# Mamba loop with the states inside the channel halves, one scan for 1024 positions, and GpSimd multiplying one half of every second step by C

**Profile.** One profiled execution on the slowest core, in us unless ns is written; L12 is line 12 of the kernel. 1 busy time (PEld: TensorE's weight loads), 2 busy tenths in 40 slices (PEclk: granted clock), 3 DMA queues, 4 the chain that ended last, 5 costly groups with the idle time before them and its releaser, 6 DMA issues. The chain is left out here.

```text
span 1997.6 us, 24488 instructions
## 1 busy us (share of the span) xinstructions
PE 1500.7 (75%) x7819; PEld 797.2 (40%) x7820; DVE 1231.3 (62%) x2045; ACT 832.7 (42%) x1278; POOL 607.4 (30%) x422
## 2 busy tenths in 40 slices
PE   7636666726666769999754888888888888883994
PEld 6212222402222435555532555545555555553442
DVE  2799999689999645555346555555555555522221
ACT  2644343354434234445351555555555555441110
POOL 1376664068666020000023222222222322203003
PEclk7869999869999889999865999999999999996997
DMA  1112220012221010000045454444445445205001
GB/s 49 37 65 74 73 74 21 13 58 84 74 73 53 0 25 1 1 1 1 5 150 172 132 164 134 152 153 142 133 152 158 139 134 162 90 1 185 19 29 50
DMA packets 147177, 161.62 MB, mean 81 GB/s; under 512 B 14623, under 2 KB 123973, under 8 KB 146976
## 3 DMA queue, kind: packets, MB, share of 16 engines
q1 hardware_dynamic: 145456, 157.03, 25.1%
q0 software_dynamic: 1648, 3.68, 0.7%
HBM read 116.23 MB, written 43.81 MB: 80 GB/s over the span
## 5 line engine op out<-in xcount | busy, mean ns | idle before, releaser
L1568 ACT ACTIVATE l_probT<-ps 128x1024 f32<-128x1024 f32 x256 | 261.9, 1023 | 264.2 <-PE ps L1467 263.8
L391 POOL TENSOR_TENSOR m_flat<-m_du,m_brow 128x1024 f32<-128x1024 f32 x128 | 306.1, 2396 | 133.2 <-DVE m_hs L623 118.5
L463 PE MATMUL ps<-m_work,ident 128*128 128x512 f32 x512 | 256.4, 624 | 113.1 <-DVE m_work L634 113.1
L534 ACT ACTIVATE ps<-m_delta,m_rate 128x512 f32<-128x512 f32 x256 | 176.9, 692 | 266.0 <-DVE m_hs L623 266.0
L1603 DVE TENSOR_REDUCE l_seen<-ps 128x1 f32<-128x128 f32 (+2 forms) x192 | 119.8, 624 | 212.2 <-PE ps L1438 212.2
L1384 POOL TENSOR_TENSOR l_band<-l_band,l_rel 128x1024 f32<-128x1024 f32 x32 | 61.2, 1912 | 470.9 <-DMA l_band<-rel_rows 470.9
L1467 PE MATMUL ps<-ident,l_band 128*128 128x128 f32 x1408 | 203.2, 278 | 0.0
L1467 PEld LDWEIGHTS ps<-ident,l_band 128*128 128x128 f32 x1408 | 195.0, 194 | 18.5 <-issue 2.1
L463 PEld LDWEIGHTS ps<-m_work,ident 128*128 128x128 f32 x512 | 88.5, 192 | 255.9 <-DVE m_work L634 164.4
L1605 DVE TENSOR_REDUCE l_seen<-ps 128x1 f32<-128x768 f32 (+2 forms) x192 | 118.5, 617 | 87.1 <-PE ps L1438 87.1
L1438 PE MATMUL ps<-l_kl,l_qs 75*128 75x512 bf16 (+3 forms) x384 | 110.7, 343 | 78.2 <-DVE l_seen L1609 52.1
(11 more groups left out here) (262 smaller groups left out, 2265.5 us busy)
## 6 DMA issues: line engine op xcount, KB each, us to landing
rel_rows<-l_rel SPq DMA_DIRECT2D x32, 1028.0 KB, 5.9
m_brow<-b_rows SPq DMA_DIRECT2D x64, 512.0 KB, 3.7
l_band<-rel_rows SPq DMA_DIRECT2D x32, 1024.0 KB, 5.7
l_band<-rel_rows SPq DMA_DIRECT2D x32, 512.0 KB, 7.0
qk_parts<-p_part SPq DMA_DIRECT2D x9, 512.0 KB, 2.7
l_qb<-qk_parts SPq DMA_DIRECT2D x96, 48.0 KB
l_qs<-qk_parts SPq DMA_DIRECT2D x96, 48.0 KB
l_kl<-qk_parts SPq DMA_DIRECT2D x96, 48.0 KB
```

The costliest lines, as they stand in the source:

```text
L391: pool.tensor_tensor(drive[:, g % RING, :], du[:, m, b * SEQ:(b + 1) * SEQ], brow[:, i % RING, :], ALU.mult)\
L463: mm = pe.matmul(ps[:, 2 * m + c, :], T["ident"][:, :], prod[:, g % RING, c * CH:(c + 1) * CH], start=False, stop=False, skip_group_check= ...
L534: act.activation(ps[:, DEC + c, :], delta[:, m, chunk(2 * b + c)], ACT.Exp, scale=rate[:, m, n:n + 1])\
L1568: act.activation(probT[:, t % NPB, :].rearrange("p (c t) -> p c t", t=CH), ps[:, bank:bank + 2, :], ACT.Exp)\
```

**Starting point.**

| what | before |
|---|---|
| median of three runs | 1996.63 us (1989.68 to 2004.4) |
| the profiled execution's own time | 1999.33 us |
| its span | 1997.6 us |
| busy: TensorE, VectorE, ScalarE, GpSimd | 1500.7, 1231.3, 832.7, 607.4 us |
| 421 to 667 us (246.0 us), inside the second layer: VectorE, GpSimd, TensorE, ScalarE busy | 245.47, 164.07, 145.64, 99.38 us |
| VectorE scans, both kinds, 128 each | 163.0 and 152.9 us busy |
| VectorE products with C, 128 | 152.7 us busy |
| GpSimd products with B, 128 | 306.1 us busy, 133.2 us idle before them |

**Task.**

```python
def mamba(x):                                   # one of two layers; ED = 256, 16 states, 1024 positions
    xn = x * rsqrt(mean(x * x) + EPS) * norm_w
    xc, z = split(xn @ Win.T)                   # 256 channels each
    xc = silu(conv4(xc) + conv_b)
    dt, Bm, Cm = split(xc @ Wx.T)               # 64, 16, 16
    delta = softplus(dt @ Wdt.T + bdt)
    deltaA = exp(delta[..., None] * -exp(A_log))
    BX = (delta * xc)[..., None] * Bm
    hs[t] = deltaA[t] * hs[t - 1] + BX[t]       # along the 1024 positions
    y = einsum('bldn,bln->bld', hs, Cm) + Dp * xc
    return (y * silu(z)) @ Wout.T
```

**Patch.** The order of the steps becomes batch, channel half, state, so two banks hold one sum at a time, and two pairs of banks hold decays. A decay and a scan cover 1024 positions in one instruction. Every step loads its own row of B and spreads its own row of C (before, once for two steps). In odd steps VectorE multiplies only positions 0 to 511 by C; ScalarE copies the second bank of C to SBUF, GpSimd multiplies positions 512 to 1023, and TensorE adds that half one step later. The gating by silu(z) is now done after each of the four sums of a layer, at steps 16, 32, 48 and at the end.

```diff
@@ shared
+        chalf = sb("chalf", [P, 2, CH])
...
-            i, m = divmod(g, NH2)
-            b, n = divmod(i, NS)
-            return b, n, m, i
+            u, n = divmod(g, NS)
+            b, m = divmod(u, NH2)
+            return b, n, m
+        def decay_pair(g):
+            return 2 + 2 * (g % 2)
@@ sync: 64 loads of a row a layer, not 32
+            for g in range(G):
+                b, n, m = place(g)
+                r = g % RING
...
+                if g >= RING:
+                    sp.wait_ge(drive_ready, g - RING + 1)
                 sp.dma_start(brow[:, r, :], b_dram[b, n:n + 1, :].broadcast_to([P, SEQ])).then_inc(row_loaded[r], 16)
@@ gpsimd
+            def weigh_half(g):
+                pool.wait_ge(c_copied, g // 2 + 1)
+                pool.wait_ge(scanned, g + 1)
+                if g >= RING:
+                    pool.wait_ge(y_summed, g - RING + 1)
+                pool.tensor_tensor(prod[:, g % RING, CH:SEQ], hs[:, g % 3, CH:SEQ], chalf[:, g // 2 % 2, :], ALU.mult)\
+                    .then_inc(pool_multiplied, 1)
...
+                if g > RING and g % 2 == 0:
+                    weigh_half(g - RING - 1)
+                pool.wait_ge(row_loaded[g % RING], 16 * (g // RING + 1))
                 if g < RING:
                     pool.wait_ge(delta_ready, g + 1)
                 else:
-                    pool.wait_ge(scanned, 2 * (g - RING) + 2)
+                    pool.wait_ge(scanned, g - RING + 1)
...
+            for g in range(G - RING - 1, G, 2):
+                weigh_half(g)
@@ tensor
+            def add_half(g, c):
+                return pe.matmul(ps[:, c, :], T["ident"][:, :], prod[:, g % RING, c * CH:(c + 1) * CH],
+                                 start=False, stop=False, skip_group_check=True)
+            def late_half(g):
+                pe.wait_ge(pool_multiplied, g // 2 + 1)
+                add_half(g, 1).then_inc(y_summed, 1)
...
                 pe.wait_ge(multiplied, g + 1)
-                if m == NH2 - 1 and i + 1 < NROW:
-                    spread_c(i + 1)
+                if g % 2:
+                    pe.wait_ge(c_copied, g // 2 + 1)
+                if g + 1 < G:
+                    spread_c(g + 1)
+                if g and g % 2 == 0:
+                    late_half(g - 1)
+                if g and n == 0:
+                    pe.wait_ge(gated, g // NS)
                     start_sum(b, m)
+                add_half(g, 0)
+                if g % 2 == 0:
+                    add_half(g, 1).then_inc(y_summed, 1)
+            late_half(G - 1)
@@ scalar
+            def copy_c(g):
+                act.wait_ge(c_spread, g + 1)
+                if g >= 4:
+                    act.wait_ge(pool_multiplied, g // 2 - 1)
+                act.activation(chalf[:, g // 2 % 2, :], ps[:, CSP + 1, :], ACT.Copy).then_inc(c_copied, 1)
...
+                if g >= 2:
+                    act.wait_ge(scanned, g - 1)
+                act.activation(ps[:, pair:pair + 2, :], delta[:, m, b * SEQ:(b + 1) * SEQ].rearrange("p (a t) -> p a t", a=2),
+                               ACT.Exp, scale=rate[:, m, n:n + 1]).then_inc(decay_ready, 1)
+                if g >= 2 and g % 2:
+                    copy_c(g - 2)
+            copy_c(G - 1)
@@ vector
+            def scan(g):
+                pair = decay_pair(g)
+                dve.wait_ge(drive_ready, g + 1)
+                if g >= 3:
+                    dve.wait_ge(multiplied, g - 2)
+                    if g % 2 == 0:
+                        dve.wait_ge(pool_multiplied, (g - 3) // 2 + 1)
+                dve.wait_ge(decay_ready, g + 1)
+                dve.tensor_tensor_scan(hs[:, g % 3, :], ps[:, pair:pair + 2, :].rearrange("p a t -> p (a t)"), drive[:, g % RING, :],
+                                       0.0, ALU.mult, ALU.add).then_inc(scanned, 1)
             def weigh(g):
...
+                if g % 2:
+                    dve.tensor_tensor(prod[:, g % RING, 0:CH], hs[:, g % 3, 0:CH], ps[:, CSP, :], ALU.mult)\
+                       .then_inc(multiplied, 1)
...
+            def gate(u):
+                b, m = divmod(u, NH2)
...
+                dve.wait_ge(y_summed, (u + 1) * NS)
+                dve.tensor_tensor(z, ps[:, 0:2, :], z, ALU.mult).then_inc(gated, 1)
...
             for g in range(G):
                 if g + 1 < G:
-                    scan(g + 1, 0)
+                    scan(g + 1)
                 weigh(g)
-                if g + 1 < G:
-                    scan(g + 1, 1)
-                if g == NS * NH2:
-                    gate(0)
+                if g and g % NS == 0:
+                    gate(g // NS - 1)
```

More of the change, by code:

```diff
@@ L294, in mamba_layer @@
         row_loaded = [sem(f"row{i}") for i in range(RING)]
-        c_spread = sem("cspread")
+        c_spread, c_copied = sem("cspread"), sem("ccopied")
+        pool_multiplied = sem("poolmul")
         decay_ready, drive_ready = sem("decay"), sem("drive")
@@ L300, in mamba_layer @@
         block = st.enter_context(nc.Block())
-        NROW = NB * NS
-        G = NROW * NH2
-        DEC, CSP = 4, 6
+        G = NB * NH2 * NS
+        CSP = 6
         def place(g):
-            i, m = divmod(g, NH2)
-            b, n = divmod(i, NS)
-            return b, n, m, i
+            u, n = divmod(g, NS)
[3 more added lines that the diff above has]
+            return 2 + 2 * (g % 2)
         @block.sync
@@ L327, in _ @@
                     sp.dma_start(cstack[k * NS:(k + 1) * NS, b, :], parts[CROW, k, t]).then_inc(c_stacked[b], 16)
-            for i in range(NROW):
-                b, n = divmod(i, NS)
-                r = i % RING
+            for g in range(G):
+                b, n, m = place(g)
+                r = g % RING
                 if n == 0:
                     sp.wait_ge(b_stored[b], 16)
-                if i == 0:
+                if g == 0:
                     sp.wait_ge(ms_ready, 1)
-                if i == 2:
+                if g == 2:
                     sp.wait_ge(b_stored[NB - 1], 16)
                     sp.wait_ge(dl_ready, NB * NH2)
-                if i >= RING:
-                    sp.wait_ge(drive_ready, NH2 * (i - RING) + NH2)
+                if g >= RING:
+                    sp.wait_ge(drive_ready, g - RING + 1)
                 sp.dma_start(brow[:, r, :], b_dram[b, n:n + 1, :].broadcast_to([P, SEQ])).then_inc(row_loaded[r], 16)
@@ L378, in _ @@
             for g in range(G):
-                b, n, m, i = place(g)
+                b, n, m = place(g)
                 if g == RING:
@@ L384, in _ @@
                     pool.wait_ge(du_ready, NH2 * b + m + 1)
-                if m == 0:
-                    pool.wait_ge(row_loaded[i % RING], 16 * (i // RING + 1))
+                if g > RING and g % 2 == 0:
+                    weigh_half(g - RING - 1)
+                pool.wait_ge(row_loaded[g % RING], 16 * (g // RING + 1))
                 if g < RING:
@@ L389, in _ @@
                 else:
-                    pool.wait_ge(scanned, 2 * (g - RING) + 2)
-                pool.tensor_tensor(drive[:, g % RING, :], du[:, m, b * SEQ:(b + 1) * SEQ], brow[:, i % RING, :], ALU.mult)\
+                    pool.wait_ge(scanned, g - RING + 1)
+                pool.tensor_tensor(drive[:, g % RING, :], du[:, m, b * SEQ:(b + 1) * SEQ], brow[:, g % RING, :], ALU.mult)\
                     .then_inc(drive_ready, 1)
+            for g in range(G - RING - 1, G, 2):
+                weigh_half(g)
         @block.tensor
@@ L431, in _, with spread_c @@
             pe.wait_ge(small, 2)
-            def spread_c(i):
-                b, n = divmod(i, NS)
+            def spread_c(g):
+                b, n, m = place(g)
                 if n == 0:
@@ L445, in start_sum @@
                 for c in range(2):
-                    pe.matmul(ps[:, 2 * m + c, :], diag_d[:, m, :], xs[:, m, chunk(2 * b + c)],
+                    pe.matmul(ps[:, c, :], diag_d[:, m, :], xs[:, m, chunk(2 * b + c)],
                               start=True, stop=False, skip_group_check=True)
+            def add_half(g, c):
[4 more added lines that the diff above has]
+                add_half(g, 1).then_inc(y_summed, 1)
             pe.wait_ge(ab_ready, NB * NH2)
@@ L451, in _ @@
             spread_c(0)
-            for m in range(NH2):
-                start_sum(0, m)
+            start_sum(0, 0)
             for g in range(G):
-                b, n, m, i = place(g)
+                b, n, m = place(g)
                 pe.wait_ge(multiplied, g + 1)
-                if m == NH2 - 1 and i + 1 < NROW:
-                    spread_c(i + 1)
-                if b and n == 0:
-                    pe.wait_ge(gated, NH2 * (b - 1) + m + 1)
+                if g % 2:
[6 more added lines that the diff above has]
+                    pe.wait_ge(gated, g // NS)
                     start_sum(b, m)
[L462 to L465, removed]
+                add_half(g, 0)
+                if g % 2 == 0:
+                    add_half(g, 1).then_inc(y_summed, 1)
+            late_half(G - 1)
```

(43 more changed lines are left out.)

**Predicted.** VectorE and GpSimd were both taken as nearly full: 6.15 to 6.2 us per two steps against 6.84 saves 42 to 45 us over 64 pairs. Less gates (11 at most) and layer ends (about 2 each): net about 33, 1963 us (1944 to 1988).

**Outcome.** The kernel now needs 0.57% less time.

The changed kernel took 1983.66 us (median of 12 runs, 1975.52 to 1988.08) against 1995.38 us before (12 runs beside them): ratio 0.9943, 95% interval 0.9924 to 0.9962. That is 11.7 us faster, where about 33 had been forecast. The profiled execution took 1975.52 us, the fastest of the twelve, so the difference of the two profiled spans (1997.6 to 1973.8 us) is larger than that of the medians. The two loops by themselves are the better measure: from the first scan of a layer to its last residual add, the layers took 231.80 and 231.23 us before and 225.91 and 226.71 us after, 10.4 us less together, about what the medians show. The change touches nothing outside them, and there the two profiled executions differ by another 13 us, which is not its doing.

A forecast was written before the change was run, and what follows sets the result against it.

The forecast's parts named there:

- the gates: Steps 16, 32 and 48: wait on the late half sum, about 1.9 us, six times, 11 us at most, partly hidden.
- the sum of what is given back: Losses set against the 42 to 45 us saved: gates 11 us at most, layer ends about 2 us each.
- the ends of the layers: End of each layer: longer chain of copy, GpSimd product and sum, about 2 us more each.
- The uncut scan: VectorE's merged scan in each loop step: 2.19 us, saving 0.12 per step.
- the half product: VectorE's product with C in odd steps: shrinks from 1.11 to about 0.60 us.
- Two undisturbed steps: VectorE's cost of two loop steps: 6.09 us, against 6.84 before.
- The rounding: Two loop steps taken as 6.15 to 6.2 us, above VectorE's 6.09, with GpSimd nearly full at about 6.1 to 6.2.
- The strongest way to the other side: GpSimd's loop products slow to 3.20 us, two steps take 8.0, kernel near 2071; slower by over 1% had chance 0.09.

**Why the prediction was wrong.**

The direction was right, the size was not: 1963 us (1944 to 1988) was forecast, 33 us of gain, and the kernel took 1983.66, a gain of 11.7 us, about a third. The time lies inside the range, near its upper end, only because the range was wide.

The main cause of the measured outcome: the change took 46 us of work off VectorE in the two loops (busy 453.2 to 407.1 us) and gave 36 us back as waits of VectorE (idle 9.8 to 45.5 us). About 30 of these are waits for TensorE: 17 us more at the gates, which depend on a late half sum, 12.0 us before products whose row of C was spread late, each behind a stretch in which TensorE's granted clock had fallen to half, and 1.5 us before the last half products. About 6 are waits for GpSimd at the loops' starts. With the late half added one step later, and left out of the result at the ends of the sums, the clock stayed up once the loops had begun, the same loops idle for 21.4 us and the kernel takes 1957.70 us, with GpSimd's work unchanged.

- The step that failed is the sum of what is given back, which had only the gates (11 us at most, partly hidden) and the ends of the layers (about 2 us each), and put TensorE's work inside the loop, and the loops' starts, at nothing without a reason. TensorE has the spreads of C (four matmuls) and four half sums in two steps, about 5.0 of 6.09 us at full clock, and in the even steps its spread was done only 0.94 us before VectorE wanted it. Its granted clock, 0.98 in the loops before, was 0.92 after. Where it fell to half, a group of three half sums took 4.54 us in place of 2.84, the spread of C came late, and VectorE waited 12.0 us in all. Adding the late half in odd steps, so that each group has two half sums, cut the falls from 13 to 2 and the waits to 5.0 us, and the kernel took 1972.75 us. The Trainium skill ("TensorE: Matmul & The Clock Gate", part "What's actually happening") names two states of this clock, 1.2 and 2.4 GHz; the trace agrees, 0.50 or 1.00 in slices of 1 us away from a transition.
- VectorE's durations held. The uncut scan was put at 2.19 us from start to start, and it took 2.20 (2.28 with the overlap); the half product took 0.58, put at 0.60. Two undisturbed steps take 6.09 to 6.10 us, put at 6.09 for VectorE.
- GpSimd did not set the pace. The forecast rounded two steps up to 6.15 to 6.2 us because GpSimd is nearly full as well; its half product took 1.29 us and its full one 2.36, and VectorE waited for it only at the start of each loop (2.6 and 3.6 us), which the forecast had left out. The rounding was too dark by 3 to 6 us over all pairs of steps, which by luck hid as much of the miss. With a quarter of the half product left to GpSimd the kernel still took 1981.96 us.
- The gates were sized right, but nothing of them was hidden. The forecast put six waits of about 1.9 us, 11 at most; they were 5 x 1.75 and 2.50, 11.25 us. With the late half left out at the sums' ends they vanished, and the kernel took 1972.84 us.
- The end of each layer was put at about 2 us more. VectorE idled 3.74 us before each last gate and 0.75 before the last half product, against 0.94 before: about 3.5 us more each. TensorE's backlog made it, not the copy and GpSimd's product that the forecast named: TensorE adds five half sums there one after the other, in 4.56 us, and GpSimd's half was ready 2.5 us before they ended.
- The strongest way to the other side that the forecast named, GpSimd's products slowing to 3.20 us beside VectorE and the kernel landing near 2071, did not come about: they took 2397 ns on average after and 2396 before. The Trainium skill ("GPSIMD Engine Reference", section "Specifications") names contention with VectorE instructions that have two SBUF inputs. The trace before fits it in one place: the 3.20 us product ran its first 1.0 us beside VectorE's sum of two SBUF tensors, while the scans and products of the loop read one operand from PSUM. No run tests it.

So of the change, the new order with uncut scans brought most: with it alone, and no half on GpSimd, the kernel took 1985.31 us, and the loops had 7.4 of the 10.4 us. GpSimd's half took 32 us of work from VectorE and cost it 29 us of waits.

What stays open: why TensorE's clock falls in the changed loop. It fell 8 to 14 times in the traces of the four kernels that add the half sums in groups of one and three in turn, with half the spreads left out as well, and 0, 2 and 0 times in the three that add them two by two, at the same number of matmuls a loop in two of these; once before, where they are added two by two as well. So it goes with the order and not with the amount of work; what about the order does it, no run separates.

**What to carry to other kernels.**

When work is taken off the engine that sets the pace, redo the sum for every engine that feeds it, step by step and not by its share of the span: here TensorE idled 2.3 us in two steps before and 1.1 after, and then its clock and the order of its instructions began to count. Where a helper engine's result comes late, put its consumer into the shortest group of the in-order queue; here that took 10.9 us off without removing any work. The last piece before a synchronisation should not be one that comes late: leaving it out took 10.8 us off. To leave it with VectorE in place of GpSimd would keep the result; no run here tried that.

**What was not expected of the hardware.**

TensorE's granted clock fell to half in the middle of a loop in which it was busier than before (184.7 of 225.9 us, against 156.4 of 231.8), for 3.4 us at a time in most cases (309.7 to 313.1 us above). Leaving out half of the spreads of C did not raise it (0.90 to 0.91). Moving the same instructions to other places did (0.92 to 0.95, and 13 falls to 2), and so did giving every step its own two half sums with as many matmuls (0.97, no fall).
